# Input projections on a feature-major x without the norm's row factor, which VectorE applies as the banks empty

**Profiler page.** How to read it: one execution, slowest core, us unless ns; L and a number is a source line. 1 busy time by engine, 2 the same in 40 slices (tenths; PEclk the granted TensorE clock), 3 DMA queues, 4 the chain that set the end, 5 groups by cost and what they waited for, 6 DMA issues and landing times.

```text
span 742.0 us, 8611 instructions
## 1 busy us (share of the span) xinstructions
PE 699.5 (94%) x3118; PEld 555.6 (75%) x3118; DVE 422.2 (57%) x770; ACT 297.1 (40%) x499; POOL 343.6 (46%) x279
## 2 busy tenths in 40 slices
PE   1899899999999999999999999999999999999990
PEld 1768645777888888888888888888888887888870
DVE  5566543799579443443447399343446765343497
ACT  1324416764333452443543442352544355403323
POOL 2110044884488668474661186678443104601521
PEclk9999999999999999999999999999999999999996
DMA  6699102000010131110210110130022002201002
GB/s 214 222 276 222 59 1 85 1 1 1 28 57 30 57 95 34 43 58 30 85 57 29 37 49 28 58 100 29 28 65 64 0 1 64 80 0 29 0 29 85
DMA packets 16089, 45.16 MB, mean 61 GB/s; under 512 B 2096, under 2 KB 2352, under 8 KB 15024
## 3 DMA queue, kind: packets, MB, share of 16 engines
q1 hardware_dynamic: 15184, 38.32, 15.5%
q0 software_dynamic: 864, 6.29, 4.1%
HBM read 42.51 MB, written 2.10 MB: 60 GB/s over the span
## 4 chain that ended last, share of the span: by engine, by line
PE 77%; DVE 13%; DMA 4%; issue 3%; ACT 2%; POOL 1%; SPq 0%; ACTq 0%; POOLq 0%; DVEq 0%
PE bank L1648 22%; PE bank L1650 22%; PE bank L1649 22%; PE bank L1732 4%; DMA raw<-in_w_in 3%; PE bank L1670 2%; DVE acc L1244 1%; DMA xres<-in_x 1%; DVE wd_lo L1396 1%; DVE rest L1425 1%; DVE stat L1154 1%; PE bank L1757 1%; PE bank L1657 1%; DVE rb L1577 1%; PE bank L1783 1%
## 5 line engine op out<-in xcount | busy, mean ns | idle before, releaser
L1648 PE MATMUL bank<-xT_hi,up_hi 128*128 128x512 f32 x390 | 153.9, 394 | 5.3 <-DVE xT_lo L1192 2.1
L495 POOL TENSOR_TENSOR up_lo<-raw,up_hi 128x1024 fp32r<-128x1024 f32 (+1 forms) x37 | 80.0, 2168 | 169.9 <-ACT up_hi L713 169.9
L1650 PE MATMUL bank<-xT_hi,up_lo 128*128 128x512 f32 x390 | 152.5, 391 | 0.0
L1649 PE MATMUL bank<-xT_lo,up_hi 128*128 128x512 f32 x390 | 152.5, 391 | 0.0
L615 POOL TENSOR_TENSOR h_lo<-hT,h_hi 128x1024 fp32r<-128x1024 f32 (+3 forms) x46 | 86.6, 1905 | 75.0 <-ACT h_hi L713 75.0
L1648 PE MATMUL bank<-wd_hi,h_hi 128*128 128x512 f32 x264 | 103.8, 393 | 1.1 <-DVE rb L1577 1.0
L1649 PE MATMUL bank<-wd_lo,h_hi 128*128 128x512 f32 x264 | 102.8, 389 | 0.0
L1650 PE MATMUL bank<-wd_hi,h_lo 128*128 128x512 f32 x264 | 102.8, 389 | 0.0
L1648 PEld LDWEIGHTS bank<-xT_hi,up_hi 128*128 128x128 f32 x390 | 73.7, 189 | 22.8 <-issue 3.8
L1650 PEld LDWEIGHTS bank<-xT_hi,up_lo 128*128 128x128 f32 x390 | 73.6, 189 | 15.6
L1649 PEld LDWEIGHTS bank<-xT_lo,up_hi 128*128 128x128 f32 x390 | 73.7, 189 | 15.0
(11 more groups left out here) (224 smaller groups left out, 1317.7 us busy)
## 6 DMA issues: line engine op xcount, KB each, us to landing
raw<-in_up_M SPq DMA_DIRECT2D x14, 512.0 KB, 3.3
wps<-in_wp POOLq DMA_DIRECT2D x6, 1024.0 KB, 11.2
raw<-in_up_F SPq DMA_DIRECT2D x11, 512.0 KB, 3.2
raw<-in_down_M SPq DMA_DIRECT2D x6, 512.0 KB, 3.5
raw<-in_w_in SPq DMA_DIRECT2D x5, 512.0 KB, 7.6
raw<-in_down_F SPq DMA_DIRECT2D x5, 512.0 KB, 3.6
raw<-in_up_E SPq DMA_DIRECT2D x10, 256.0 KB, 2.9
xres<-in_x SPq DMA_DIRECT2D x4, 512.0 KB, 7.6
```

The lines of the kernel that those rows point to most:

```text
L495: pool.tensor_tensor(dst, src, hi.bitcast(F32), ALU.subtract).then_inc(S[f"w_lo{slot}"], 1)
L1648: pe.matmul(out, s_hi, m_hi, start=first, stop=False, skip_group_check=onto)
L1649: pe.matmul(out, s_hi, m_lo, start=False, stop=False, skip_group_check=onto)
L1650: return pe.matmul(out, s_lo, m_hi, start=False, stop=last, skip_group_check=onto)
```

**Timings so far.**

| what | value |
|---|---|
| time, median of 3 | 742.14 us |
| profiled execution: its time, its span | 743.91 us, 742.0 us |
| PE, VectorE (DVE), ACT, GpSimd (POOL) busy | 699.5, 422.2, 297.1, 343.6 us |
| first P1 matmul; first mix product | 22.02; 91.07 us |
| PE idle inside P1, the longest two | 1.7 us (issue), 1.4 us (up_lo of the last piece) |
| 32 block transposes of x on PE | two of 8 among the P1 groups, 1.03 us each; 16 before |
| DVE split of a w_in piece (L1229) | 1.2 us |
| DVE opening step of a convolution (L1242) | 0.75 us |
| longest PE wait to 160 us | 15.6 us, for xn |

**Reference program.**

```python
def rmsnorm(x, w):                       # EPS = 1e-5
    return x * jax.lax.rsqrt(jnp.mean(x * x, axis=-1, keepdims=True) + EPS) * w
...
h = rmsnorm(hidden_states, ln1_w)        # x: 1024 tokens x 512 features
zxbcdt = h @ w_in.T                      # 1284 outputs
z, xs, Bs, Cs, dt = jnp.split(zxbcdt, ...)   # 512, 128, 128, 512, 4
xBC = concat([xs, Bs, Cs])               # 768 = 6 tiles of 128
xBC = silu(causal_conv4(xBC) + conv_b)   # depthwise, 4 taps along the tokens
dt = softplus(dt + dt_bias)
...                                      # Mamba-2 scan in 8 chunks of 128 tokens
y = Y.reshape(B, L, D_INNER) * silu(z)
h = res + y @ w_out.T                    # then an MLP, three more layers with layer norms
# last layer: logits = hidden @ gate_w.T (8 outputs), top-2 routing
```

**Patch.** x is also read feature-major (xT, arranged on the host). ACT and VectorE split xT times the gain ln1 into high and low directly, with no norm factor and no transposes. The products of P1 then lack the factor of each token; VectorE computes the factors from token-major x meanwhile, ACT spreads them on a diagonal, one f32 matmul with ones per half makes a row of factors on all partitions (r_row), and VectorE multiplies each bank by it as it empties it. Silu of z becomes a pass of its own on ACT. The dt product gets its factor when dt is formed. All w_in low parts are made on VectorE, where GpSimd made the first two. The thin products keep high and low weights side by side (8 or 16 columns), so that two passes do for three, and the turning matmul adds the two parts with a folded identity. The transfers are reordered, the last w_in piece ahead of w_out, the first wp block earlier; the decay sums move two mix groups later.

```diff
+P1_BANKS = (0, 1, 2, 3, 6, 7, 0, 1) + (2, 3, 0, 1) * 3
...
+            def load_xT(half, pair):
+                at, cols = slice(2 * pair, 2 * pair + 2), slice(half * HALF, (half + 1) * HALF)
+                sp.dma_start(x_f[:, at, cols], t["xT"][:, at, cols]).then_inc(S[f"xT_in{2 * half + pair}"], 16)
+            sp.dma_start(ln1[:, :], t["ln1"]).then_inc(S["ln1_in"], 16)
+            load_win(0)
+            for i in range(2):
+                load_xT(0, i)
+            load_win(1)
             load_x(0)
-            load_gain(0, ln1)
             load_x(1)
-            load_win(0)
+            for i in range(2):
+                load_xT(1, i)
             load_x(2)
             load_x(3)
-            load_win(1)
             for dst, name in ((dtw, "dtw"), (gw, "gw"), (conv_w, "conv_w"), (conv_b, "conv_b")):
                 sp.dma_start(dst[:], t[name]).then_inc(S["small_in"], 16)
             sp.dma_start(heads_in[:, :, :], t["heads"].unsqueeze(0).to_broadcast([P, 3, NH])
                          ).then_inc(S["small_in"], 16)
             load_win(2)
+            sp.dma_start(wps[:, :, :], t["wp"][0]).then_inc(S["wp_first"], 16)
             load_win(3)
-            load_gain(1, ln2)
-            load_gain(3, beta)
-            sp.dma_start(wps[:, :, :], t["wp"][0]).then_inc(S["wp_first"], 16)
+            load_gain(0, ln2)
+            load_gain(1, gamma)
+            load_gain(2, beta)
             sp.dma_start(wv[:, :, :], t["wv"]).then_inc(S["wv_in"], 16)
-            wait(sp, "xn_done", NT)
-            load_gain(2, gamma)
+            load_win(4)
...
-            load_win(4)
...
+            for cols in (NH, 8):
+                pool.tensor_tensor(fold[cols][0:2 * cols, :], ident[0:2 * cols, 0:cols], ident[0:2 * cols, cols:2 * cols],
+                                   ALU.add).then_inc(S["consts"], 1)
...
-            def evac_p1(g):
-                piece, half, f = P1[g]
-                i = 2 * piece + f
-                act.wait_ge(S["p1_mm"], g + 1)
-                if i < NCONV:
-                    copy(xBC[:, i, TAPS - 1 + half * HALF:TAPS - 1 + (half + 1) * HALF], bank[g % 4][:, :], "p1_done")
-                else:
-                    act.activation(z[:, i - NCONV, half * HALF:(half + 1) * HALF], bank[g % 4][:, :],
-                                   ACT.Silu).then_inc(S["p1_done"], 1)
-            for j in range(4):
-                evac_hi(j, j, 6 + j % 2)
+            def x_hi(half, k):
+                wait(act, f"xT_in{2 * half + k // 2}", 16)
+                at = slice(half * HALF, (half + 1) * HALF)
+                act.activation(xT_hi[:, k, at], x_f[:, k, at], ACT.Copy, scale=ln1[:, k:k + 1]).then_inc(S["x1_hi"], 1)
+            def diagonal(half):
+                act.wait_ge(S["r1_done"], half + 1)
+                for i in range(BATCH):
+                    ins = act.activation(rb[half][:, i * P:(i + 1) * P], ident[:, :], ACT.Copy,
+                                         scale=ry[:, BATCH * half + i:BATCH * half + i + 1])
+                ins.then_inc(S["diag_done"], 1)
+            def row(half):
+                act.wait_ge(S["r1_mm"], half + 1)
+                copy(r_row[:, half, :], bank[4 + half][:, :], "r1_row")
+            act.wait_ge(S["ln1_in"], 16)
+            for k in range(KD):
+                x_hi(0, k)
             hi_win(1)
-            for g in range(4):
-                evac_p1(g)
-                if g % 2:
-                    for j in (g + 3, g + 4):
-                        evac_hi(j, j, 6 + j % 2)
-            act.wait_ge(S["pads"], 1)
+            act.wait_ge(S["consts"], 5)
+            for k in range(KD):
+                x_hi(1, k)
+            diagonal(0)
+            row(0)
             def conv_silu(i):
@@ -777,27 +788,37 @@
                 act.activation(xBC[:, i, TAPS - 1:], acc[i % 2][:, :], ACT.Silu, bias=conv_b[:, i:i + 1]
                                ).then_inc(S["conv_silu"], 1)
+            def z_silu(g):
+                piece, half, f = P1[g]
+                act.wait_ge(S["p1_done"], g + 1)
+                zt = z[:, 2 * piece + f - NCONV, half * HALF:(half + 1) * HALF]
+                act.activation(zt, zt, ACT.Silu)
+            act.wait_ge(S["p1_mm"], 6)
+            hi_win(2)
+            diagonal(1)
+            row(1)
+            act.wait_ge(S["p1_mm"], 8)
+            hi_win(3)
+            for half in range(2):
+                act.wait_ge(S["dtT_mm"], half + 1)
+                copy(xn[half][0:2 * NH, :], bank[6 + half][0:2 * NH, :], "dtT_done")
             act.wait_ge(S["small_in"], 16 * 5)
-            for piece in range(5):
-                if piece == 0:
-                    evac_p1(4)
-                    evac_p1(5)
-                elif piece == 1:
-                    evac_p1(6)
-                    evac_p1(7)
-                else:
-                    for g in range(4 * piece, 4 * piece + 4):
-                        evac_p1(g)
-                if piece == 1:
-                    for half in range(2):
-                        act.wait_ge(S["dtT_mm"], half + 1)
-                        copy(xn[half][0:NH, :], bank[4 + half][0:NH, :], "dtT_done")
-                if piece + 2 < 5:
-                    hi_win(piece + 2)
-                if 1 <= piece <= 3:
-                    conv_silu(2 * piece - 2)
-                    conv_silu(2 * piece - 1)
+            conv_silu(0)
+            conv_silu(1)
+            act.wait_ge(S["p1_mm"], 12)
+            hi_win(4)
+            conv_silu(2)
+            z_silu(12)
+            z_silu(13)
+            conv_silu(3)
+            z_silu(14)
+            z_silu(15)
+            conv_silu(4)
+            for g in range(16, 20):
+                z_silu(g)
+            conv_silu(5)
...
-            for first in (0, BATCH):
-                def loaded(i):
-                    if i % 2 == 0:
-                        dve.wait_ge(S[f"x_in{(first + i) // 2}"], 16)
-                begin_norm("rms", [xres[:, first + i, :] for i in range(BATCH)], loaded)
-                finish_norm(BATCH)
-                for i in range(BATCH):
-                    j = first + i
-                    scaled(xres[:, j, :], i, j % 2, ln1, j - 1)
-                    if i >= 2:
-                        evac_lo(j - 2, j - 2, 6 + j % 2)
-                for j in (first + 2, first + 3):
-                    evac_lo(j, j, 6 + j % 2)
-            dve.wait_ge(S["small_in"], 16 * 5)
-            for w, w_hi, w_lo in ((dtw, dtw_hi, dtw_lo), (gw, gw_hi, gw_lo)):
-                link(dve.tensor_copy(w_hi[:, :, :], w[:, :, :]))
-                dve.tensor_tensor(w_lo[:, :, :], w[:, :, :], w_hi[:, :, :].bitcast(F32), ALU.subtract
-                                  ).then_inc(S["small_split"], 1)
             def lo_win(piece):
                 s = piece % 2
@@ -1229,14 +1230,52 @@
                 dve.tensor_tensor(up_lo[s][:, :, :, :], raw[s][:, :].rearrange("p (a k n) -> p a k n", a=2, k=KD),
                                   up_hi[s][:, :, :, :].bitcast(F32), ALU.subtract).then_inc(S[f"w_lo{s}"], 1)
-            for i in range(NCONV):
-                if i % 2 == 0:
-                    dve.wait_ge(S["p1_done"], max(2 * i + 4, 6))
-                else:
-                    lo_win(2 + i // 2)
-                if i == 0:
-                    dve.wait_ge(S["pads"], 1)
+            def x_lo(half, k):
+                at = slice(half * HALF, (half + 1) * HALF)
+                dve.wait_ge(S["x1_hi"], KD * half + k + 1)
+                dve.scalar_tensor_tensor(out=xT_lo[:, k, at], in0=x_f[:, k, at], scalar=ln1[:, k:k + 1],
+                                         in1=xT_hi[:, k, at].bitcast(F32), op0=ALU.mult, op1=ALU.subtract
+                                         ).then_inc(S["x1_lo"], 1)
+            def row_factors(half, between):
+                first = BATCH * half
+                def loaded(i):
+                    if i % 2 == 0:
+                        dve.wait_ge(S[f"x_in{(first + i) // 2}"], 16)
+                begin_norm("rms", [xres[:, first + i, :] for i in range(BATCH)], loaded, slot=first)
+                finish_norm(BATCH, slot=first, between=between, done="r1_done")
+            def evac_p1(g):
+                piece, half, f = P1[g]
+                i = 2 * piece + f
+                dve.wait_ge(S["p1_mm"], g + 1)
+                dve.wait_ge(S["r1_row"], half + 1)
+                out = (xBC[:, i, TAPS - 1 + half * HALF:TAPS - 1 + (half + 1) * HALF] if i < NCONV
+                       else z[:, i - NCONV, half * HALF:(half + 1) * HALF])
+                dve.tensor_tensor(out, bank[P1_BANKS[g]][:, :], r_row[:, half, :], ALU.mult).then_inc(S["p1_done"], 1)
+            lo_win(0)
+            dve.wait_ge(S["ln1_in"], 16)
+            for k in range(KD):
+                x_lo(0, k)
+            lo_win(1)
+            row_factors(0, lambda i: x_lo(1, i) if i < KD else None)
+            row_factors(1, lambda i: evac_p1(i) if i < 4 else None)
+            lo_win(2)
```

(203 more changed lines are left out.)

**Effect.** The edit saved 1.7% of the run time.

The kernel takes 729.68 us after the change, the median of 4 runs (728.54 to 730.7), against 741.83 us before (4 runs, 740.81 to 742.97): ratio 0.983, 95% interval 0.9811 to 0.9848. It is 12.2 us faster; the forecast was 723 us, 19 us faster.

What follows compares the result with a forecast made beforehand. One chain, PE's projections and then mix, was taken to set the end, with VectorE nearly as long. 12 + 1.8 + 0.3 + 3 = 17 us at mix, plus about 2 in E: 742 - 17 - 2 = 723 us, range 717 to 731.

Steps and rivals of the forecast that it cites:

- The start: First projection matmul: forecast near 10 us instead of 22.02, 12 us sooner, needing only the first weight piece, x and their splits.
- The stretch from the first matmul to the mix products: PE's projections: 1.8 us saved on thin matmuls, 0.3 on transposes against row products, 3 on stops.
- the 1.7 and 1.4 us stops: PE's stops before the second half (1.7) and for the last weight piece's split (1.4): should mostly go.
- VectorE does not hold PE up: Projections: VectorE nearly as long as PE, 59 us before the last eviction, ending near 68; mix at 72 to 76.
- The rival of the forecast: Projections from the eighth group: VectorE's order holds PE's banks, twelve times 1.6 us or more, giving 743 us; slower 0.02.
- The decay sums: Mix groups: decay chain ends sooner and is asked for two groups later, so no wait there.
- Thin products in two passes: Projections and E: 16 thin matmuls of 0.23 us remain of 24, saving 1.8 us at each place.
- What moves the start of mix moves the end: Mix products to the end: later stages hang on one chain, so the 17 us gained at mix reach the end.
- The second thin product: In stage E: the thin product there gives 1.8 us more.

**Why the prediction was right, and why it was too large by seven microseconds.**

The change made the kernel 12.2 us faster (729.68 for 741.83 us), as forecast in direction, and the range of 717 to 731 held it, near its upper end; 723 was forecast. The main cause of the gain is the early start of the projections: with the split of a feature-major x in place of row factors, scaling and transposes, the first projection matmul starts at 7.87 us instead of 22.02. When two token-major transfers were put back ahead of the first weight piece, that start moved by 2.7 us and the kernel took 732.2 us, 2.5 us more (0.8 by the ratios to before, so the direction is shown better than the size).

- **The start: right, the size low.** It was forecast near 10 us, 12 us sooner, with the weight piece landing near 6.5. The piece landed by 4.75 us, and the gain was 14.15 us.
- **The stretch from the first matmul to the mix products: too large.** Transposes, the 1.7 and 1.4 us stops and a third of the thin passes were to go for two f32 row products of 0.9 us each, 5 us in all. The stops went, and the row products took 0.86 and 1.12 us, but the stretch became only 3.2 us shorter; the thin passes (below) are most of what is missing. Mix starts at 73.68 us, and 74 was forecast: it was luck that the start's error and this one cancel.
- **VectorE does not hold PE up: right.** It was put at 59 us of work ahead of the last eviction, ending near 68 if it never idled, with mix at 72 to 76. It was busy for 54.9 us up to that eviction at 72.94, having waited for PE and for the row of factors in between, and PE stops 0.8 us for it. But this holds only while the weight pieces land in time. With the last weight piece issued behind w_out again it took 33.9 us to land instead of 12.5, PE stopped for 10.0 us, then ran at a granted clock of 0.50, and the kernel took 741.9 us, against 743.66 for the kernel before beside it: nearly the whole gain was gone. Of the stop some 4.6 us are the piece's lateness and 5.4 the convolution and the eviction that stand behind its split on VectorE's list. In the old order, where ACT emptied the banks, the last piece cost a stop of 1.4 us. The rival of the forecast, VectorE's order holding PE's banks behind convolutions and a late piece, is what that run shows for one piece; the change avoids it by the piece's place in the queue.
- **The decay sums: right.** They were said to be asked for late enough not to wait, and PE does not wait for them. When they were asked for two groups earlier, PE waited 1.64 us for them, and the kernel took 732.87 us.
- **Thin products in two passes: the term was mis-sized.** The forecast took 1.8 us at each of two places, 16 matmuls fewer at 0.23 us, and left out what the folding costs. A transpose of the small block was one instruction; the f32 matmul that turns and adds appears as two, and eight of them take 1.9 us where eight transposes took 0.7. So by these rows each place gains 0.6 us, not 1.8. With three passes put back the kernel took 729.83 us, the same as with two, and its span was 0.4 us longer. The Trainium skill gives the transpose mode, in "TensorE: Matmul & The Clock Gate", section Terms, as four times faster for FP32. The trace agrees in direction: the f32 matmuls took 2.8 times as long as the transposes (1.87 against 0.66 us), on blocks of 8 and of 4 rows.
- **"What moves the start of mix moves the end": wrong by 3 to 4 us, the largest miss.** The forecast carried the gain at mix to the end whole and had no term for where the tiles lie. The lead in the traces is 17.4 us at mix and still at the first residual add of the MLP (233.6 before, 216.2 after); at the last (516.0 and 501.1) it is 14.9. No wait is there and the clock is full; PE issues 1372 matmuls in 310 us instead of 1386. The new small tiles had moved all later tiles by 224 bytes, from a multiple of 64 to 32 bytes past one. The kernel before with that move alone took 746.92 us for 743.66 and issued 1373, with 284.9 us from the first add to the last where it had 282.4; the kernel after with 32 bytes more took 725.32 us and issued 1384, with 282.5 us between the adds. So about 4 us (4.4 by the medians, 3.8 between the traces) of the 6.7 between forecast and time are layout. The second thin product, after the MLP blocks, is another 1.2 (1.8 forecast, 0.6 by rows); the shortfall of the first is already in the start of mix, which came on time. The last 1 to 2 us are not assigned: they are no more than the median of before moves from one measurement to another (741.83 to 743.66).

What stays open is which of the moved tiles is the one that must be aligned, and why. The kernel before and the same kernel with its tiles moved by 224 bytes differ unevenly: the mean of the products of xT_hi and up_hi, neither of which moved, went from 391 to 393 ns and that of xs_hi and ux_hi, which moved, from 389 to 392, while that of wd_hi and h_hi, which moved too, stayed at 391.

**What to carry to other kernels.**

When a change adds or resizes small tiles, look at the byte offset of all tiles placed after them: 32 bytes cost about 4 us of 730 here and cost nothing to give back. When evictions move to an engine that also splits weights, a late transfer on its list holds the evictions behind it and with them PE (10.0 us here), so put those transfers first; and price the instruction that undoes a saving (here the turning in f32) with the saving itself.

**What the runs showed of the hardware that was not expected.**

- **With the tiles 32 bytes past a multiple of 64, PE was 1% slower.** 1386 and 1384 matmuls in 310 us at offsets 135296 and 135552, 1373 and 1372 at 135520, PE busy throughout and clock 1.00. A VectorE operation on the moved tiles was slower too: its median over all 17 is 693 ns at each of the three offsets, but its mean is 871 ns at 135520 and 729 or 730 at the others, as some of the 17 take up to 1266 ns instead of at most 893. Its row in after, then in the kernel moved by 32 bytes (busy us, mean ns, idle before):

```profile
L1571 DVE TENSOR_TENSOR hT<-hT,up_odd 128x512 f32<-128x512 f32 x17 | 14.8, 871 | 0.6
```

```profile
L1572 DVE TENSOR_TENSOR hT<-hT,up_odd 128x512 f32<-128x512 f32 x17 | 12.4, 729 | 0.6
```

  The Trainium skill's page "SBUF — State Buffer", section Operand start alignment, asks for a start at a multiple of the element size and says "This is about legality, not speed". All three offsets are legal by it, and the runs here show that they are not equally fast.

- **Half clock in mid-run.** In the kernel with token-major x first, and in the one with early decay sums, PE was granted half clock (0.50 to 0.52, the lower of its two levels, 1.2 GHz) for about 3 us while it was busy. The stages of the latter:

```profile
632.00:635.00 3.00, 3.00 (x21) 2.54 (x21) 1.33 (x9) 1.63 (x3) 1.33 (x2) 1.00 0.20 77
635.00:638.00 3.00, 3.00 (x9) 2.29 (x9) 1.18 (x2) 0.00 (x0) 1.18 (x1) 0.52 0.00 0
```

  and ahead of it, in its timeline:

```profile
632.37 1.95 PE L1771 MATMUL bank<-fold,xn 16*128 16x8 f32 x16
```

  What PE did just before was the turning, sixteen matmuls of 8 columns. The kernel with token-major x first fell after the same products at 51.97 and at 634.88 us; after has them at 629.92 us and kept its clock. So these small f32 products may carry a risk of a microsecond or two beside their own length, but that is not shown: the kernel before, which has transposes in their place, also had an execution with a mean granted clock of 0.985 (748.6 us) where its others had 0.988 to 0.992.

- **The place in the queue set a transfer's landing.** 512 KB issued at 30.36 us, ahead of the two w_out pieces, landed 12.5 us later; issued at 29.55, with the two w_out pieces ahead of it, it landed 33.9 us later.
